# Last attention of a four-layer model: second channel's products on GpSimd, decay's exponential in an earlier stage, first scans by halves

## What was changed

Six edits, all for the last attention. The mixing of the second block of `r` becomes a scaled copy on ScalarE (`past`) and an addition on GpSimd. `grow` and `out2 * v` of block 1 are computed by GpSimd instead of VectorE. The exponential of the decay is taken by ScalarE in the stage of the third layer's attention, two stages earlier, and VectorE negates it at the head of the stage. VectorE waits for each half of the keys before the scans of that half, instead of for both halves. Buffers and semaphores are added for this.

```diff
--- before.py
+++ after.py
@@ -109,6 +109,7 @@
     decay = keep("decay", [P, NL * CH * NB])
     unread = keep("unread", [P, NL])
     gain = keep("gain", [P, NB])
+    growth = keep("growth", [P, 2])
     mod = keep("mod", [P, 3, CH, NT])
 
     wqkv = keep("ahead", [P, 2, CH, 3 * P])
@@ -131,6 +132,7 @@
     x_added = sem("x_added")
     ADDED = {1: 0, 2: 4, 3: 8, 5: 12, 6: 16, 7: 20}
     ld_w1, ld_wqkv, ld_fw = sem("ld_l1_w1"), (sem("ld_l2_wqkv0"), sem("ld_l2_wqkv1")), sem("ld_l2_w")
+    growth_ready = sem("growth_ready")
     ld_we, ld_gate, ld_plan, ld_dn = sem("ld_we"), sem("ld_gate"), sem("ld_plan"), sem("ld_dn")
     ld_gu = sem("ld_gu0"), sem("ld_gu1")
     gu_high, gu_low = sem("gu_high"), sem("gu_low")
@@ -2541,6 +2543,7 @@
                     step(n, n % PER, n // PER)
                 sums_evac(STEPS - 1, 1)
                 piece_act(act, *later_piece(3 * ITER - 1))
+                act.activation(growth[:, :], vecs[:, VEC["decay"][0]:VEC["decay"][0] + 2], ACT.Exp).then_inc(growth_ready, 1)
                 next_sigmoid(act, l + 1)
                 turned(STEPS - 1, 1)
                 for n in range(3):
@@ -2796,7 +2799,8 @@
             ps = st.enter_context(nc.psum_tensor("V_ps", [P, 8, HALF], F32))
             keep1, keep2 = sb("keep1", [P, CH, NT]), sb("keep2", [P, CH, NT])
             out1, out2 = sb("out1", [P, CH, NT]), sig
-            names = "ld_w w_exp scaled mixed done evac diff_ready exp_ready num_ready top_ready rwkv_ready".split()
+            past = sb("past", [P, NB, T - 1])
+            names = "ld_w rest_ready past_ready r_mixed grow_ready kept_ready scaled mixed done evac diff_ready exp_ready num_ready top_ready rwkv_ready".split()
             s = {n: sem("V_" + n) for n in names}
             block = st.enter_context(nc.Block())
             half = lambda h: slice(h * HALF, (h + 1) * HALF)
@@ -2818,6 +2822,12 @@
 
             @block.gpsimd
             def _(pool):
+                pool.wait_ge(s["past_ready"], 1)
+                m = wave(mixed[:, 2, 1, :])[:, :, 1:T]
+                pool.tensor_tensor(m, m, past[:, :, :], ALU.add).then_inc(s["r_mixed"], 1)
+                pool.wait_ge(s["exp_ready"], 3)
+                pool.wait_ge(s["evac"], 8)
+                pool.tensor_tensor(grow[:, 1, :], keep2[:, 1, :], v[:, 1, :], ALU.mult).then_inc(s["grow_ready"], 1)
                 for ch, first, n in ((0, 0, NB), (1, 0, NB // 2), (1, NB // 2, NB // 2)):
                     if first == 0:
                         pool.wait_ge(s["num_ready"], ch + 1)
@@ -2829,6 +2839,10 @@
                         pool.wait_ge(s["evac"], 12)
                     rb = wave(r[:, ch, :])[:, b, :]
                     pool.tensor_tensor(rb, rb, x, ALU.mult).then_inc(s["top_ready"], 1)
+                    if ch == 0:
+                        pool.wait_ge(s["exp_ready"], 4)
+                        pool.tensor_tensor(k[:, 1, :], out2[:, 1, :], v[:, 1, :], ALU.mult).then_inc(s["kept_ready"], 1)
+                        pool.wait_ge(s["kept_ready"], 1)
                 for c in range(2):
                     pool.wait_ge(gu_high, c + 1)
                     pool.tensor_tensor(wgu_lo[:, c, :], wgu[:, c, :], wgu_hi[:, c, :], ALU.subtract).then_inc(gu_low, 1)
@@ -2840,7 +2854,9 @@
                 for j, n in enumerate(("mk", "mv", "mr")):
                     for ch in range(CH):
                         act.activation(mixed[:, j, ch, :], xin[:, ch, :], ACT.Identity, scale=vec(n, ch)).then_inc(s["scaled"], 1)
-                act.activation(rest[:, 6:8], vecs[:, VEC["decay"][0]:VEC["decay"][0] + 2], ACT.Exp).then_inc(s["w_exp"], 1)
+                act.wait_ge(s["rest_ready"], 1)
+                act.activation(past[:, :, :], wave(xin[:, 1, :])[:, :, 0:T - 1], ACT.Identity,
+                               scale=rest[:, 5:6]).then_inc(s["past_ready"], 1)
 
                 def evac(g):
                     dst, ch, h = (k, v, r)[g // 4], g // 2 % 2, g % 2
@@ -2884,20 +2900,23 @@
                 dve.memset(top[:, :, :, 0:1], LOW)
                 dve.memset(num[:, :, :, 0:1], 0.0)
                 dve.memset(den[:, :, :, 0:1], 0.0)
-                dstep.link(dve.tensor_scalar(rest[:, 0:6], vecs[:, VEC["mk"][0]:VEC["mk"][0] + 6], -1.0, 1.0, ALU.mult, ALU.add))
+                dve.wait_ge(growth_ready, 1)
+                dve.tensor_scalar(rest[:, 6:8], growth[:, :], -1.0, None, ALU.mult)
+                dve.tensor_scalar(rest[:, 0:6], vecs[:, VEC["mk"][0]:VEC["mk"][0] + 6], -1.0, 1.0, ALU.mult,
+                                  ALU.add).then_inc(s["rest_ready"], 1)
+                dve.wait_ge(s["rest_ready"], 1)
                 for j in range(3):
-                    for ch in range(CH):
+                    for ch in range(CH if j < 2 else 1):
                         dve.wait_ge(s["scaled"], 2 * j + ch + 1)
                         m = wave(mixed[:, j, ch, :])[:, :, 1:T]
                         ins = dve.scalar_tensor_tensor(out=m, in0=wave(xin[:, ch, :])[:, :, 0:T - 1],
                                                        scalar=rest[:, 2 * j + ch:2 * j + ch + 1], in1=m, op0=ALU.mult, op1=ALU.add)
                     ins.then_inc(s["mixed"], 1)
-                dve.wait_ge(s["w_exp"], 1)
-                dstep.link(dve.tensor_scalar(rest[:, 6:8], rest[:, 6:8], -1.0, None, ALU.mult))
                 for ch in range(CH):
-                    dve.wait_ge(s["evac"], 2 * ch + 2)
                     decayed, first, kc = rest[:, 6 + ch:7 + ch], vec("first", ch), wave(k[:, ch, :])
                     for b in range(NB):
+                        if b % 2 == 0:
+                            dve.wait_ge(s["evac"], 2 * ch + b // 2 + 1)
                         ins = dve.tensor_tensor_scan(top[:, ch, b, 1:T + 1], decayed.to_broadcast([P, T]),
                                                      k[:, ch, b * T:(b + 1) * T], LOW, ALU.add, ALU.max)
                     dstep.link(ins)
@@ -2908,8 +2927,11 @@
                                              op0=ALU.add, op1=ALU.subtract).then_inc(s["diff_ready"], 1)
                 for ch in range(CH):
                     dve.wait_ge(s["exp_ready"], 2 * ch + 1)
-                    dve.wait_ge(s["evac"], 2 * ch + 6)
-                    dstep.link(dve.tensor_tensor(grow[:, ch, :], keep2[:, ch, :], v[:, ch, :], ALU.mult))
+                    if ch == 0:
+                        dve.wait_ge(s["evac"], 6)
+                        dstep.link(dve.tensor_tensor(grow[:, ch, :], keep2[:, ch, :], v[:, ch, :], ALU.mult))
+                    else:
+                        dve.wait_ge(s["grow_ready"], 1)
                     for b in range(NB):
                         c = slice(b * T, (b + 1) * T)
                         dve.tensor_tensor_scan(num[:, ch, b, 1:T + 1], keep1[:, ch, c], grow[:, ch, c], 0.0, ALU.mult, ALU.add)
@@ -2919,7 +2941,11 @@
                                                      ALU.mult, ALU.add)
                     dstep.mark(ins)
                     dve.wait_ge(s["exp_ready"], 2 * ch + 2)
-                    dstep.link(dve.tensor_tensor(k[:, ch, :], out2[:, ch, :], v[:, ch, :], ALU.mult))
+                    if ch == 0:
+                        dstep.mark(dve.tensor_tensor(k[:, ch, :], out2[:, ch, :], v[:, ch, :], ALU.mult))
+                    else:
+                        dve.wait_ge(s["kept_ready"], 1)
+                    dstep.wait()
                     d, e1, e2 = den[:, ch, :, 0:T], wave(out1[:, ch, :]), wave(out2[:, ch, :])
                     dstep.link(dve.tensor_tensor(d, d, e1, ALU.mult))
                     dve.tensor_tensor(e2, d, e2, ALU.add).then_inc(s["num_ready"], 1)
@@ -2944,6 +2970,8 @@
                     j, m, h = g // 4, g // 2 % 2, g % 2
                     if j < 3:
                         pe.wait_ge(s["mixed"], j + 1)
+                        if j == 2:
+                            pe.wait_ge(s["r_mixed"], 1)
                     else:
                         m, h = h, m
                         if g == 12:
```

## The program it belongs to

```python
shifted = jnp.pad(x, ((0, 0), (1, 0), (0, 0)))[:, :-1]
xk = x * time_mix_k + shifted * (1 - time_mix_k)      # xv and xr alike
k, v, r = xk @ Wk.T, xv @ Wv.T, xr @ Wr.T
w, u = -jnp.exp(time_decay), time_first
def step(carry, kv_t):
    num, den, mx = carry
    kt, vt = kv_t
    mo = jnp.maximum(mx, kt + u)
    e1, e2 = jnp.exp(mx - mo), jnp.exp(kt + u - mo)
    out = (e1 * num + e2 * vt) / (e1 * den + e2)
    ms = jnp.maximum(mx + w, kt)
    e1s, e2s = jnp.exp(mx + w - ms), jnp.exp(kt - ms)
    return (e1s * num + e2s * vt, e1s * den + e2s, ms), out
return (jax.nn.sigmoid(r) * scan(step, k, v)) @ Wo.T
```

## Where the time went without the edit

| what | value |
|---|---|
| median of 3 runs | 1263.73 us (1258.35 to 1267.84) |
| profiled execution | 1264.46 us, its span 1262.7 us, mean granted clock 0.977 |
| TensorE busy (matmuls) | 1174.6 us, 93% |
| VectorE busy | 918.2 us, 73% |
| ScalarE busy | 654.2 us, 52% |
| GpSimd busy | 529.8 us, 42% |
| the stage of the change | about 1065 to 1126 us of the span |

### Profiler output for the unedited kernel

One profiled execution on the slowest core, in us unless ns is written; L12 is line 12 of the kernel. 1 busy time (PEld: TensorE's weight loads), 2 busy tenths in 40 slices (PEclk: granted clock), 3 DMA queues, 4 the chain that ended last, 5 costly groups with the idle time before them and its releaser, 6 DMA issues. The chain is left out here.

```text
span 1262.7 us, 17290 instructions
## 1 busy us (share of the span) xinstructions
PE 1174.6 (93%) x5894; PEld 820.7 (65%) x5894; DVE 918.2 (73%) x1859; ACT 654.2 (52%) x1531; POOL 529.8 (42%) x457
## 2 busy tenths in 40 slices
PE   6989999999998999999989998999999997688998
PEld 2455656556556767433358884899999993247777
DVE  8867777676757997983453334699999999976544
ACT  3267776767655554733525442544444445914442
POOL 1057776676532231541035331355555541232561
PEclk9989999999999999999979998999999999889999
DMA  2132222121111102400155432111111102024123
GB/s 101 32 82 60 51 55 56 43 60 25 34 37 33 43 21 58 163 1 1 57 204 180 170 128 80 54 33 37 34 35 35 35 6 79 8 103 145 64 75 103
DMA packets 35494, 82.67 MB, mean 65 GB/s; under 512 B 6336, under 2 KB 17731, under 8 KB 32848
## 3 DMA queue, kind: packets, MB, share of 16 engines
q1 hardware_dynamic: 29584, 70.50, 17.7%
q0 software_dynamic: 3744, 8.98, 2.3%
q10 hardware_dynamic: 2080, 2.10, 0.5%
HBM read 61.96 MB, written 10.35 MB: 57 GB/s over the span
## 5 line engine op out<-in xcount | busy, mean ns | idle before, releaser
L196 POOL TENSOR_TENSOR sums<-scans 128x512 f32<-128x512 f32 x56 | 75.3, 1345 | 300.8 <-DVE scans L179 191.1
L603 POOL TENSOR_TENSOR probs<-probs,stats 128x512 f32<-128x512 f32 x64 | 84.8, 1325 | 105.9 <-DVE stats L775 105.9
L665 ACT ACTIVATE probs<-ps_s,stats 128x256 f32<-128x256 f32 (+1 forms) x256 | 104.4, 426 | 29.6 <-DVE stats L769 29.3
L213 DVE RECIPROCAL sums<-sums 128x256 f32<-128x256 f32 x56 | 97.4, 1740 | 21.6 <-POOL sums L201 21.6
L769 DVE CUSTOM_DVE_ANT_0 ps_s<-ps_s,mask 128x256 f32<-128x256 f32 (+1 forms) x256 | 83.2, 386 | 25.7 <-PE ps_s L901 25.4
L201 POOL TENSOR_TENSOR sums<-sums,terms 128x512 f32<-128x512 f32 x56 | 76.0, 1357 | 4.4
L2642 PE MATMUL K_ps_kvp<-K_wqkv_hi,K_xin_hi 128*128 128x256 f32 x256 | 74.7, 292 | 0.0
L672 ACT ACTIVATE probT<-ps_t 128x768 f32<-128x768 f32 x64 | 52.2, 816 | 40.7 <-PE ps_t L912 40.7
L877 PE MATMUL ps_p<-xin,wkvq 128*128 128x512 f32 x144 | 69.3, 604 | 4.0 <-ACT qraw L654 2.0
L2642 PE MATMUL K_ps_kvp<-K_wqkv_lo,K_xin_hi 128*128 128x256 f32 x256 | 72.3, 282 | 0.0
L2642 PE MATMUL K_ps_kvp<-K_wqkv_hi,K_xin_lo 128*128 128x256 f32 x256 | 72.2, 282 | 0.0
(11 more groups left out here) (496 smaller groups left out, 3395.3 us busy)
## 6 DMA issues: line engine op xcount, KB each, us to landing
E_fc<-l_fc_dram SPq DMA_DIRECT2D x16, 1024.0 KB, 7.5
qswap<-qraw SPq DMA_DIRECT2D x60, 128.0 KB, 2.3
ahead<-l_wqkv_dram SPq DMA_DIRECT2D x16, 384.0 KB, 3.2
L3we<-L_we_dram SPq DMA_DIRECT2D x8, 608.0 KB, 8.4
L0wgu<-L_w_dram SPq DMA_DIRECT2D x14, 256.0 KB, 2.6
wkvq<-w_l0a_dram SPq DMA_DIRECT2D x4, 512.0 KB, 4.1
wo<-w_l0a_dram SPq DMA_DIRECT2D x4, 512.0 KB, 3.6
chosen_out_scratch<-R_zeros SPq DMA_DIRECT2D x8, 256.0 KB, 5.5
```

Of the source, the lines that this page charges most:

```text
L196: pstep.mark(pool.tensor_tensor(sums[:, k, :, :], scans[:, k, :, 0, :], scans[:, k, :, 1, :], ALU.add))
L213: dstep.mark(dve.reciprocal(den, den))
L603: pool.tensor_tensor(p1, p1, rs[:, 0:2].unsqueeze(2).to_broadcast([P, 2, T]), ALU.mult)
L665: ins = act.activation(dst[:, i % 2, :], src[:, i % 2, :], ACT.Exp, bias=stats[:, g % 4, 4 + i:5 + i], scale=-1.0, accum_out=stats[:, g % ...
```

## Timing with the edit

Run time stayed within half a per cent, up by 0.33%.

The changed kernel takes 1266.7 us (median of 12 runs, 1262.92 to 1270.78), the kernel before 1263.12 us (median of 12, 1258.35 to 1267.84). The ratio is 1.0033 with a 95% interval of 1.0017 to 1.0048, and the medians are 3.6 us apart: the change makes the kernel slower, by 2 to 6 us, where about 1 us of gain was forecast.

A forecast was written before the change was run, and what follows sets the result against it. VectorE was taken to set the end of the changed stage. Numerator scans 0.2 us earlier, 1.2 us saved in the second channel and 0.5 us taken back gave about -1 us: 1262.8 us, 8 in 10 between 1258 and 1267 us.

The forecast's parts named there:

- The last product moved (`out2 * v`): Second channel, before the denominator: VectorE saves the 1.20 us product, with about 0.5 us taken back.
- the price of running beside GpSimd: Second channel: GpSimd's product runs beside VectorE's multiplication, a like one having taken 1.49 us; about 0.5 us taken back.
- The product moved ahead of GpSimd's chain (`grow`): Middle: a 2.2 us product delays GpSimd's three by about 1.0 us; VectorE saves 1.22 us, numerator scans start 0.2 us earlier.
- The head: Stage's start: eviction some 0.4 us earlier and scans another 0.5 us earlier; 0.4 us of 0.9 kept.
- a bit: Second channel: an unsized allowance for scans beside GpSimd, taken back along with about 0.5 us.
- The table load is only moved: Head: the 1.28 us exponential and table load go, but the terms' first exponential pays the load; the first product waits.
- the 0.4 us that the forecast kept: Head: the part of the 0.9 us earlier start kept after the moved table load, already within the middle's times.
- The strongest way to the other side: Engines' products wait whole: about 1 us at mixing, 1 at channel 1's product, 2 at the last; 1266 us, no chance given.
- The rival, that a longer idle gap of TensorE makes the last stage slower by the clock: Last stage: posed in a follow-up, not the prediction; growth of 1 to 4 us, kernel 1268 us or more, no chance given.

## Review

### Why the prediction was wrong

Forecast was a gain of about 1 us (1262.8 us, within 1258 to 1267 us); measured was 1266.7 us against 1263.12 us, 0.33% slower with an interval of 0.17 to 0.48%. The time lies in the range, the direction is wrong. That it lies in the range is no merit of the reasoning: the range was set by the scatter between runs, 9 us wide, and holds a gain of 1 us and a loss of 3 us alike.

The main cause: GpSimd's elementwise operations and VectorE's operations with two inputs in SBUF wait for each other, the later one until the earlier one is done, and GpSimd's own chain, on which VectorE waits, was made longer. The stage of the change grew from 62.81 us to 65.72 us, and with the three operations back on VectorE (both products of the second block and the mixing) it took 62.73 us again and the kernel 1262.83 us (ratio to the kernel before 1.0001, against 1.0031 for the changed kernel run beside it). The 2.91 us are 1.08, 0.83 and 1.00 us, measured by putting the parts back one after another:

- **The last product moved (`out2 * v`): forecast a saving of 1.2 us with 0.5 us taken back, measured a loss of 1.08 us.** The step that failed is the price of running beside GpSimd: 0.5 us were put for it, and 2.04 us were measured. The multiplication of VectorE took 3.27 us instead of 1.23 us when it began 0.14 us behind GpSimd's product of 2.33 us, and it ended 1.08 us behind that product's end: it waited for the product and then ran. With this product back on VectorE the multiplication took 1.23 us, and the stage fell by 1.08 us. The saving was smaller than its row too, 1.03 us from the numerator scans to the reciprocal instead of 1.2 us. The trace of the kernel before had shown it at half the width (1.49 us instead of 0.69 us beside a 1.09 us operation), and the forecast read it as a slowing of some tenths and not as a wait for what is left of the other's operation. The Trainium skill ("SBUF — State Buffer", section "SBUF: two separate sides") describes the port pair that VectorE and GpSimd share as "an **exclusive lock**, not a bandwidth split", also for VectorE operations with two SBUF inputs. By that rule the trace agrees: the multiplication with two inputs waits, and the reciprocal with one input took 3.35 us for 512 columns both beside GpSimd's products and with GpSimd idle.
- **The product moved ahead of GpSimd's chain (`grow`): forecast the multiplication 1.0 us later and the scans behind it 0.2 us earlier, measured a wait of 2.35 us where 0.27 us had been.** Of that wait's 2.08 us more, all went with the product put back; the other 1.00 us by which the multiplication came later (3.08 us in all) is the head's. GpSimd had been just in time for the end of VectorE's reciprocal (1102.16 against 1101.99 us), so work that delayed its three products was bound to be waited for. The mechanism was foreseen, its size was not: the product took 3.07 us, not 2.2 us, since it met VectorE's addition, and it began only at 30.19 us in the stage, when ScalarE had its exponential ready, 1.82 us later than in the kernel before. Taken alone, this product costs 2.08 us of waiting for 1.24 us saved, or 0.83 us of the stage.
- **The head: forecast 0.4 us gained, measured 1.00 us lost.** The scans did begin 1.05 us earlier, but while GpSimd ran its new addition (2.17 us): one scan of 256 columns took 2.28 us instead of 0.67 us. With the mixing back on VectorE the head's loss was gone and the stage 1.08 us shorter. The sum had no term for this: it took back "a bit" for scans beside GpSimd in the second channel, and nothing in the head.
- **The table load is only moved: right, but larger than its term.** It took 1.28 us at the head before and takes 1.28 us between the first terms now, and VectorE waited 0.36 to 0.37 us behind it. With the table loaded in ScalarE's idle time the first product came 0.44 us earlier, and the exponential that GpSimd's `grow` waits for 1.28 us earlier. Of the 0.4 us that the forecast kept, 0.08 us was left with all the moved work back on VectorE. That is why the earlier exponential and the scans by halves, taken alone, left the kernel where it was (ratio 1.0001).

The strongest way to the other side had been named in the forecast, that the engines' operations wait for each other whole, about 1 us at the mixing, 1 us at `grow` and 2 us at the last product, with 1266 us as its price. That is what happened: the four scans took 1.59 us more (4.03 instead of 2.44 us), `grow` on GpSimd 0.90 us more than the products behind it, and the multiplication 2.04 us more.

The rival, that a longer idle gap of TensorE makes the last stage slower by the clock, does not explain the 2.91 us, which lie in the stage of the change; for what is beyond them it is not settled. A delay of 3.40 us put into the kernel before, with none of the moved work, made the ratio 1.0027 (3.4 us), and the last stage took 133.45 us, no more than the 134.54 us before. But TensorE's gap was 16.05 us there and 17.78 us in the changed kernel. The medians of the changed kernel and its ratios lie 0.5 to 1.3 us above what its stage accounts for (1.0033 and 1.0031 of 1263 us are 4.2 and 3.9 us); that is within the intervals. The last stage took 135.0 to 138.5 us in the four profiles with a product of the second block on GpSimd and 133.1 to 134.5 us in the four others, so a further cost of the change there is not excluded, and its cause stays open.

### What to carry to other kernels

In this kernel, work moved from VectorE to GpSimd was off VectorE's chain only where VectorE was then in one-input operations or idle. For each moved operation, look in the timeline at what VectorE runs in that window, and charge the whole rest of GpSimd's operation when VectorE's has two inputs in SBUF: moving 1.2 us of VectorE work as a 2.3 us GpSimd operation here cost 2.0 us at the meeting. Ask too when the moved operation's inputs are ready. And an engine that VectorE waits for by 0.27 us has little room for more work ahead of what is waited for, however idle it looks over the span (GpSimd was 42% busy). A table load is removed only if the next user of the table no longer needs it: otherwise ask on whose path it lands.

### What the runs showed of the hardware that was not expected

- The hold works both ways, and a scan is held too. GpSimd's product took 3.07 us where VectorE's addition of 1.23 us had begun 0.36 us earlier, against 2.17 us beside a reciprocal; a scan of 256 columns took 2.28 us beside GpSimd's addition. With the table loaded early, GpSimd's product began 0.46 us ahead of an addition of VectorE, and that took 3.25 us.
- An operation of VectorE with one of its two inputs in PSUM was not held. In the kernel before, GpSimd's subtraction of 512 columns ran from 1122.00 to 1123.73 us, and two additions of VectorE on 512 columns each, with one input in PSUM, took 1.28 us together from 1122.51 us; one such addition took 0.69 us with GpSimd idle. The subtraction itself took 1.73 us, its twin ahead of it 1.26 us: it had begun beside VectorE's multiplication with both inputs in SBUF.
- A switch of ScalarE's table cost its chain what the load's row shows: the gap from the second to the third activation of the terms grew from 1.07 us to 2.35 us, by 1.28 us. The Trainium skill ("ScalarE: Activation LUTs", section "What ACT_TABLE_LOAD costs") gives about 1283 ns for the load, which agrees, and about 2.66 us with a drain, which this place in the trace does not show; the measurement decides.
- The last stage of the same kernel took 138.14 us in one execution, at a granted clock of 0.93, and 135.1 us in another, at 0.96, while the stage of the change took 65.72 and 65.74 us. For a change of this size the stage's own length says more than a median over the whole kernel.
